# Five kept blocks a group instead of six, and a kept step's logarithm and reciprocal moved back in ScalarE's order

## What was changed

The kept steps are 2, 5, 8, 11 and 14 of each group instead of 1, 4, 6, 9, 12 and 14. Layer 2 starts its columns at 2 instead of 1. In ScalarE's order of layer 1, a kept step k now issues only the weigh of step k - 2; its logarithm comes behind the two of step k + 1, and its reciprocal behind the weigh that follows. TensorE's waits on the count of logarithms are unchanged.

```diff
--- before.py
+++ after.py
@@ -55,8 +55,10 @@
 RATES = 4
 BANK = 512
 LN_EXP = "natural_log_exp_and_others"
+KEEP = 3
+KEPT = 2
 OUT = 5
-KEPT_STEPS = (1, 4, 6, 9, 12, 14)
+KEPT_STEPS = tuple(range(KEPT, K, KEEP))
 RAWS = len(KEPT_STEPS)
 STAGED = (len(KEPT_STEPS[0::2]), len(KEPT_STEPS[1::2]))
 
@@ -80,7 +82,7 @@
 
 def column(g, k):
 
-    return k if isinstance(g, int) and g == 0 else (k + KEPT_STEPS[0]) % K
+    return k if isinstance(g, int) and g == 0 else (k + KEPT) % K
 
 
 def plain2_no(g, k):
@@ -302,9 +304,9 @@
                 if k == ROWS_AT + 2:
                     keep_rows(g - 1)
                 if k - OUT in KEPT_STEPS:
-                    keep_raw(g, KEPT_STEPS.index(k - OUT))
+                    keep_raw(g, (k - OUT) // KEEP)
                 if K + k - OUT in KEPT_STEPS and not (isinstance(g, int) and g == 1):
-                    keep_raw(g - 1, KEPT_STEPS.index(K + k - OUT))
+                    keep_raw(g - 1, (K + k - OUT) // KEEP)
 
         group(1)
         with sp.Fori(2, G) as g:
@@ -312,7 +314,7 @@
         fetch_rows(G - 1)
         for step in KEPT_STEPS:
             if step + OUT >= K:
-                keep_raw(G - 1, KEPT_STEPS.index(step))
+                keep_raw(G - 1, step // KEEP)
 
     def keep_last_rows(sp):
         sp.wait_ge(x1_ready, G)
@@ -407,7 +409,7 @@
                                      ACT.Ln, bias=TINY).then_inc(ln_done, 1)
 
         def reciprocal(g, k):
-            act.wait_ge(ln_done, 2 * (K * g + k) + 2)
+            act.wait_ge(ln_done, 2 * (K * g + k + raw(g, k)) + 2)
             e = edge[:, k % EDGES, :]
             nc.scalar.activation(e, e, ACT.Exp, scale=-1.0).then_inc(recip_done, 1)
 
@@ -431,9 +433,13 @@
             for k in range(K):
                 if raw(g, k):
                     weigh(g, k - 2)
+                    continue
                 logarithm(g, k)
-                if not raw(g, k):
-                    weigh(g, k - 2)
+                if raw(g, k - 1):
+                    logarithm(g, k - 1)
+                weigh(g, k - 2)
+                if raw(g, k - 1):
+                    reciprocal(g, k - 1)
                 reciprocal(g, k)
                 if k == K - 1:
                     group_root(act, g - 1)
@@ -478,7 +484,7 @@
 
         def mask_raw(g, k):
             c, n = K * g + k, raw_no(g, k)
-            q = KEPT_STEPS.index(k)
+            q = k // KEEP
 
             dve.wait_ge(raw_kept[q % 2], 16 * (STAGED[q % 2] * (g - 1) + q // 2 + 1))
             for s in range(2):
@@ -919,7 +925,7 @@
                     if not isinstance(g, int) and c == 0:
                         sp.sem_inc(slot_free, 1)
                     if raw(g, c):
-                        sp.dma_start(kept_rows[k % SLOTS], rows_turned[g, KEPT_STEPS.index(c)]
+                        sp.dma_start(kept_rows[k % SLOTS], rows_turned[g, c // KEEP]
                                      ).then_inc(adj_here[k % SLOTS], 16)
                     else:
                         sp.dma_start(adj_slot[:, k % SLOTS], adj_v[g, :, :, c * CW:(c + 1) * CW]
```

## The program it belongs to

```python
h = jnp.maximum(_layernorm(x, axis=-1), 0.0)
# layer 1
msg = h @ W + B
sens = jnp.exp(-(1.0 / adj - 1.0) ** 2 / (2.0 * 0.5 * 0.5))
weights = jnp.where(adj < 1.0, sens, 0.0)
x = x + weights @ msg
# layer 2
h = jnp.maximum(_layernorm(x, axis=-1), 0.0)
g = jax.nn.relu(adj @ h @ gcn_w + gcn_b)
x = x + _mamba(layernorm(g))        # a state-space scan over the 8192 rows, 256 channels, 16 states
```

## The kernel as it stood

| | us |
|---|---|
| median of 3 runs (3043.92 to 3045.94) | 3044.61 |
| the profiled execution | 3047.55 |
| its span | 3045.8 |
| TensorE matmul busy | 2872.8 |
| VectorE busy | 2748.4 |
| ScalarE busy | 2420.9 |
| GpSimd busy | 1371.8 |

### Its profile

The page is one execution under the profiler, slowest core; times in us unless marked ns, Lnnn a source line. Parts: engine busy times, 40 slices in busy tenths (PEclk is TensorE's granted clock), DMA queues, the critical chain, the costliest instruction groups (busy, mean ns, idle before and its releaser), DMA issues.

```text
span 3045.8 us, 36639 instructions
## 1 busy us (share of the span) xinstructions
PE 2872.8 (94%) x12008; PEld 1642.6 (54%) x12008; DVE 2748.4 (90%) x2335; ACT 2420.9 (79%) x2666; POOL 1371.8 (45%) x1096
## 2 busy tenths in 40 slices
PE   4999999999999999999999999999999999999976
PEld 4755555555555555555565555555555555555422
DVE  7999999999999999999502999999999999999998
ACT  5799999999999999999645766677777666777752
POOL 2402122212222221222200777777767777777665
PEclk9999999999999999999999999999999999999988
DMA  8488888888888888888566878887887887878632
GB/s 235 142 250 269 255 265 261 267 273 259 267 259 263 267 258 269 256 274 263 187 188 229 306 290 309 293 300 285 306 300 288 293 310 292 301 285 306 247 115 93
DMA packets 308002, 790.01 MB, mean 259 GB/s; under 512 B 15401, under 2 KB 49714, under 8 KB 268466
## 3 DMA queue, kind: packets, MB, share of 16 engines
q1 hardware_dynamic: 307890, 788.66, 78.4%
HBM read 684.79 MB, written 103.81 MB: 259 GB/s over the span
## 4 chain that ended last, share of the span: by engine, by line
DVE 38%; PE 26%; issue 20%; ACT 12%; POOL 2%; DMA 1%; SPq 1%; DVEq 1%; ACTq 0%; POOLq 0%
PE ps_layer L1340 12%; DVE hs L1273 11%; DVE edge L506 7%; DVE adj_slot L476 5%; DVE stage L486 5%; PE ps_layer L1320 4%; PE ps_layer L623 4%; ACT edge L412 3%; PE ps_layer L611 2%; ACT edge L406 2%; DVE conv L1214 2%; DVE edge L492 2%; ACT edge L400 2%; POOL whole L991 2%; ACT edge L393 2%
## 5 line engine op out<-in xcount | busy, mean ns | idle before, releaser
L623 PE MATMUL ps_layer<-edge,msg 128*128 128x512 f32 x2048 | 920.7, 593 | 1.4 <-DVE msg L469 1.4
L970 POOL TENSOR_TENSOR y<-y,hc 128x1024 f32<-128x1024 f32 x224 | 528.5, 2359 | 327.4 <-DVE hc L1282 327.4
L1273 DVE TENSOR_TENSOR_SCAN hs<-da,state,ps_layer 128x512 f32<-128x512 f32 x512 | 625.2, 1261 | 5.7 <-POOL whole L991 3.2
L611 PE MATMUL ps_layer<-ident,adj_slot 128*128 128x128 f32 x4096 | 525.2, 280 | 100.5 <-DVE adj_slot L476 50.1
L506 DVE SCALAR_TENSOR_TENSOR edge<-edge 128x2048 f32<-128x2048 f32 x256 | 597.8, 2335 | 18.7 <-ACT edge L412 18.6
L1340 PE MATMUL ps_layer<-whole,h 128*128 128x512 f32 x1328 | 610.7, 594 | 0.0
L611 PEld LDWEIGHTS ps_layer<-ident,adj_slot 128*128 128x128 f32 x4096 | 468.3, 143 | 260.2 <-ACT edge L406 126.8
L1161 ACT ACTIVATE whole<-ps_layer 128x512 f32<-128x512 f32 x664 | 359.7, 593 | 282.1 <-PE ps_layer L1320 281.1
L623 PEld LDWEIGHTS ps_layer<-edge,msg 128*128 128x128 f32 x2048 | 369.9, 190 | 372.5 <-issue 370.9
L393 ACT ACTIVATE edge<-edge 128x2048 f32<-128x2048 f32 x256 | 490.7, 1917 | 4.4 <-DVE edge L506 4.3
L412 ACT ACTIVATE edge<-edge 128x2048 f32<-128x2048 f32 x256 | 489.4, 1912 | 2.9
(11 more groups left out here) (115 smaller groups left out, 2398.3 us busy)
## 6 DMA issues: line engine op xcount, KB each, us to landing
adj_slot<-in_adj_dram SPq DMA_DIRECT2D x422, 1024.0 KB, 7.2
bc_sb<-bc_rows SPq DMA_DIRECT2D x128, 1024.0 KB, 7.4
rows_turned<-stage SPq DMA_DIRECT2D x90, 1024.0 KB, 8.9
adj_slot<-rows_turned SPq DMA_DIRECT2D x90, 1024.0 KB, 10.2
x_both<-in_x_dram SPq DMA_DIRECT2D x16, 256.0 KB, 8.1
out_dram<-x_both SPq DMA_DIRECT2D x16, 256.0 KB, 2.5
og<-out_dram SPq DMA_DIRECT2D x16, 256.0 KB, 5.8
out_dram<-og SPq DMA_DIRECT2D x16, 256.0 KB, 9.0
```

The lines of the kernel that those rows point to most:

```text
L611: ins = nc.tensor.transpose(slot_of(g, k, s)[:, b * GR + r * P:b * GR + (r + 1) * P], adj_slot[:, k % SLOTS, r, (2 * s + b) * P:(2 * s + b ...
L623: ins = nc.tensor.matmul(acc, msg[:, j, :], edge[:, k % EDGES, b * GR:(b + 1) * GR], start=(j == 0), stop=(j == N // P - 1))
L970: nc.gpsimd.tensor_tensor(v, v, hc[:, k % 2], ALU.add).then_inc(y_added, 1)
L1273: nc.vector.tensor_tensor_scan(hs[:, b, h, :], da[:, k % RATES, h, :], dbu[:, h, :], state[:, k, h:h + 1], ALU.mult, ALU.add).then_inc(sca ...
```

## Measured

Slower: a run takes 3.0% more time than it did.

The changed kernel took 3135.91 us (median of 4 runs, 3135.25 to 3140.19) against 3044.27 us of the kernel before (median of 4 runs, 3043.74 to 3045.94): ratio 1.0303, 95% interval 1.0285 to 1.0321. It is 3% slower.

What follows compares the result with a forecast made beforehand. The prediction took ScalarE to bound layer 1 and TensorE layer 2, with first groups and tail unchanged. It summed 3044.6 - 13 + 29 = 3061 us and predicted 3060 us, 8 times in 10 between 3048 and 3073.

Steps and rivals of the forecast that it cites:

- layer 1 wins 13 us: Layer 1, fifteen groups: ScalarE's idle time of 1.25 us a group mostly goes, 0.9 us a group, 13 us in all.
- layer 2 loses 29 us: Layer 2, fifteen groups: added transposes on TensorE, taken as the limit, cost 1.95 us a group, 29 us in all.
- That it would be slower: Whole kernel: slower by over 0.2%, chance 0.86; within 0.2% 0.10, faster by over 0.2% 0.04.
- The new order lets the kept logarithm run later, so most of ScalarE's idle time should go: 0.9 us a group won.: Layer 1, ScalarE: of 1.25 us idle a group, 0.9 us is won; 5.4 us in 650 stood before the kept logarithm.
- One kept step less gives VectorE slack, and ScalarE becomes the limit alone.: Layer 1: VectorE loses two copies of 1215 ns, 2.4 us a group; ScalarE keeps its work and alone limits.
- Turning the second step after a kept one waits for the kept logarithm, later than it must.: Layer 1, TensorE's turn: a counter-effect, the wait for the kept logarithm ends some 2 us later than it must.
- Every block no longer kept has to be turned in layer 2, at a cost of 1.95 us a group, 29 us in all.: Layer 2, TensorE: 16 more transposes, 2.1 us a group, little of it absorbed by idle time; 1.95 us a group taken.

## Review

### Why the prediction was wrong

The prediction was 3060 us, between 3048 and 3073: layer 1 wins 13 us, layer 2 loses 29 us. The change took the kernel from 3044.27 to 3135.91 us. That it would be slower was right by luck: the forecast loss was to come in layer 2, which lost about nothing, and layer 1, which was to win, lost 86 us. Both terms of the sum failed.

**The main cause.** In layer 1 the kept step's reciprocal now stands behind the next step's two logarithms, the kept logarithm and a weigh. VectorE needs it for the kept step's exponent step, and behind that, in VectorE's fixed order, come a mask, another exponent step and the next kept step's copies. So from one kept step to the next a ring closes that is longer than what any engine in it has to do: 17.3 to 19.4 us from copies to copies within a group, where ScalarE's own work is 16.3 us. TensorE is part of it: the mask comes late, TensorE's turns behind it come late (123.7 us of waiting between 150 and 1600 us, before 10.4), and ScalarE's logarithms wait for those turns (75.2 us in 60 waits there, none before). VectorE waited for the reciprocal once at each of the 75 kept steps, 153.0 us in all. With the new kept steps and the old order of ScalarE the kernel took 3036.93 us, so the order alone costs 99 us; with the old six kept steps and the new order it took 3159.21 us, 114 us more than before.

**The new order lets the kept logarithm run later, so most of ScalarE's idle time should go: 0.9 us a group won.** This is the step that failed. It priced the order by the wait that it takes away, 5.4 us ahead of the kept logarithm in 650 us, which did fall, to 2.7 us. It did not follow the reciprocal that was moved along, to the engine that waits for it, and put no price on that. With the reciprocal issued one place earlier, ahead of the weigh, the kernel took 3082.07 us, 54 us less. With the logarithm back in its own step and only the reciprocal late it was 3203.44 us with the weigh ahead of it and 3079.82 us without: 124 us for the place of one instruction of 1.9 us (a part of them by way of TensorE's clock, granted at 0.96 and 0.99). So the late reciprocal does the harm. Once it is behind the weigh, the late logarithm is even worth 68 us (3203.44 against 3135.91 us), as ScalarE takes the next step's logarithms first instead of waiting for VectorE's mask of the kept block (73.6 us in 650 us against 2.7).

**One kept step less gives VectorE slack, and ScalarE becomes the limit alone.** Right with the old order: with five kept steps ScalarE was busy 642.45 of 650 us and VectorE 620.57 (before 640.96 and 638.08). Layer 1 then ended 12.2 us earlier than before (its last multiply started at 1495.2 us, before at 1507.4). That this is near the 13 us forecast is luck: it came without the new order, a group took 89.0 us for 89.5 and so won 0.5 us and not 0.9, and the other 5 us had been won by the end of the first of the fifteen groups.

**Turning the second step after a kept one waits for the kept logarithm, later than it must.** True of the program, worth nothing measurable: with TensorE waiting only for the buffers that it needs the kernel took 3135.02 us.

**Every block no longer kept has to be turned in layer 2, at a cost of 1.95 us a group, 29 us in all.** This step failed too. The work came: 184 more transposes in 900 us, busy 22.6 us longer, 2.2 us a group. The time did not: from first to last scan layer 2 took 1359.3 us, before 1359.6. TensorE was busy 884.48 of 900 us before and 899.59 after. I had read 98% busy as the limit, and it was not, as the added work did not slow it. What set the pace instead is argued and not shown: VectorE was busy 861.20 and 863.41 us, the same, and in the chain of what released what its scan was the largest line before (24.5%, against 18.8% for TensorE's multiplies). That points to VectorE's fixed order of scans, with TensorE filling its gaps. The chain of after has 61.4% for those multiplies at the same pace, and no run took work off VectorE there. The 2.2 us a group went into two places. The rise of 15.1 us in busy time, out of 15.4 us of idle time ahead of the turns, takes 1.5 us. The rest is overlap: the busy times of TensorE's ten largest groups of instructions add up to 87.7 us more than its own busy time before and to 96.2 us more after, so another 0.8 us a group ran beside a neighbour in the profile. After the change TensorE has no idle time left there. Where it alone has work, from the end of layer 1 to the first scan, the changed kernel took 168.4 us against 166.6, 1.8 us more, about one group's turned block.

What stays open: with the reciprocal one place earlier, behind the next step's logarithms but ahead of the weigh, a loss of 43 to 45 us against the old order remains (3079.82 with the logarithm in its own step and 3082.07 with it late, against 3036.93 us, all with five kept steps). The trace of the first shows it as 17.0 to 17.2 us between copies instead of 16.3 to 16.6, and 18.5 instead of 17.1 where VectorE adds x, but no run took these parts one by one.

### What to carry to other kernels

When an instruction is moved back in one engine's order, look up who waits for its result, and what stands behind that waiter in its own order. If the path comes back to the moved instruction's inputs, add up the whole ring, copies, masks and the third engine's turns too, and compare it with the busiest engine's work for the same steps: whatever is over is paid at every turn. Three engines at 95% or more have no slack to hide such a ring in; and, the other way, an engine 98% busy is not the limit by that alone: here it took in 2.2 us more work a group without a change in pace.

### What the runs showed of the hardware

The granted clock of TensorE can fall because of these waits. The timeline and the windows of the changed kernel:

```profile
979.83 3.44 PE L617 MATMUL ps_layer<-ident,adj_slot 128*128 128x128 f32 x16 [2.29 <-DVE adj_slot L482]
...
986.73 1.91 PE L617 MATMUL ps_layer<-ident,adj_slot 128*128 128x128 f32 x16
```

```profile
965.00:978.00 13.00, 11.45 (x51) 6.46 (x49) 12.93 (x12) 10.93 (x9) 3.62 (x8) 1.00 0.77 203
978.00:983.50 5.50, 3.67 (x17) 3.58 (x18) 3.92 (x3) 5.50 (x4) 0.00 (x0) 0.69 0.85 311
983.50:1000.00 16.50, 16.50 (x75) 9.96 (x74) 13.41 (x8) 13.77 (x10) 0.00 (x0) 1.00 0.77 209
```

After an idle time of 2.29 us the 16 transposes of a turn took 3.44 us instead of 1.91, and the mean granted clock of the 5.5 us around it was 0.69, a part of it at the lower level (1.2 GHz) and the rest at the upper (2.4 GHz). An equally long idle time ahead of 1039.70 us was followed by a turn of 1.96 us, so such a gap does not always bring the fall. The Trainium skill, "TensorE: Matmul & The Clock Gate", section "What's actually happening", says that the throttled state is the default and activity releases it; the rows agree with that direction. A fall costs about 1.5 us at the turn, and the ring hands it on: from that turn to the first copies of the next group it took 31.56 us (979.83 to 1011.39), and 29.90 us in the group after it (1076.33 to 1106.23), where the same turn followed the same idle time of 2.29 us in 1.96 us. Between 600 and 1250 us this turn was slow in every second group (788.49, 979.83 and 1171.16 us). An estimate from these: 1.7 us in every second of fifteen groups, some 12 of the 92 us lost. In the kernel before, the granted clock of this stretch was 1.00. So the fall is a follower of the waits, and by the estimate it adds about an eighth of the loss.
